# A table of slot places per batch in the second expert layer, and the first batch's last routing part moved behind a normalization

## The diff under test

It gives the table of places a dimension for the batch, so that parts 1 and 2 write and read another table than part 0, and drops the wait in `many_slots`. In the last quad it puts part 0's slots and scatter from 0.5 and 0.6 to 2.6 and 2.7, which is behind `normalize` (2.5) and the loads (2.3) in the list. `pick` and `rank` stay. No other wait is edited; L3114 stays.

```diff
-        ("where", [P, TILES, TOP_K], I32),
+        ("where", [P, BATCH, TILES, TOP_K], I32),
...
-                places = [(0.1, route["pick"]), (0.4, lambda: route["rank"](take_single, give_single)), (0.5, route["slots"])]
-                places += [(0.6, part) for part in route["scatter"]]
+                places = [(0.1, route["pick"]), (0.4, lambda: route["rank"](take_single, give_single)), (2.6, route["slots"])]
+                places += [(2.7, part) for part in route["scatter"]]
...
             def many_slots(part):
-                _, t0, n = PARTS[part]
+                b, t0, n = PARTS[part]
...
-                if part:
-                    q.wait_ge(scattered[0], "many", TILES * TOP_K - 1)
-                dve.tensor_scalar(M.where[:, t0:t0 + n, :], M.best[:, 0:n, 0:TOP_K], -1.0, None, ALU.add
+                dve.tensor_scalar(M.where[:, b, t0:t0 + n, :], M.best[:, 0:n, 0:TOP_K], -1.0, None, ALU.add
...
-                    pool.indirect_dma_start(many_x, bass.IndirectOffsetOnAxis(M.where[:, t, k:k + 1], 0),
+                    pool.indirect_dma_start(many_x, bass.IndirectOffsetOnAxis(M.where[:, b, t, k:k + 1], 0),
```

## What the kernel has to compute

```python
scores = jax.nn.sigmoid(x @ gate_w)
topk_w, topk_i = jax.lax.top_k(scores, TOP_K)                     # TOP_K = 6 of 32
topk_w = topk_w / (jnp.sum(topk_w, axis=-1, keepdims=True) + 1e-20)
act = jax.nn.silu(g) * u                                          # g, u: 96 wide per expert
routed = jnp.einsum('tef,efd,te->td', act, wd, combine)
shared = jax.nn.silu(x @ sg) * (x @ su) @ sd                      # 192 wide, for every token
return routed + shared
```

## Baseline

| | |
|---|---|
| time, median of 3 executions | 1672.91 us (1670.02 to 1682.65) |
| the profiled execution's own time | 1666.9 us |
| its span | 1665.2 us |
| mean granted TensorE clock | 0.880 of full speed |
| busy: PE, DVE, ACT, POOL | 82%, 65%, 50%, 34% of the span |
| chain that ended last, by engine | PE 56%, DVE 23%, POOL 8%, ACT 7% |

### Profiler output for the unedited kernel

One profiled execution on the slowest core, in us unless ns is written; L12 is line 12 of the kernel. 1 busy time (PEld: TensorE's weight loads), 2 busy tenths in 40 slices (PEclk: granted clock), 3 DMA queues, 4 the chain that ended last, 5 costly groups with the idle time before them and its releaser, 6 DMA issues.

```text
span 1665.2 us, 27032 instructions
## 1 busy us (share of the span) xinstructions
PE 1369.2 (82%) x10104; PEld 880.1 (53%) x10104; DVE 1083.1 (65%) x2291; ACT 830.2 (50%) x1208; POOL 570.2 (34%) x674
## 2 busy tenths in 40 slices
PE   6377755686689999799999899889999886999982
PEld 4233443342468877444444555444554353799971
DVE  7678896866553354867777566667767545455676
ACT  2466625665343343236666355566657531366660
POOL 7477344547201103110111001001110476666660
PEclk8599985987789999759999899989989877999996
DMA  2690000002211100000000000000001355577875
GB/s 88 212 353 35 1 1 1 1 1 86 72 43 64 39 17 27 16 1 1 2 2 1 1 1 1 1 1 1 2 1 64 141 197 197 166 213 211 259 260 205
DMA packets 69078, 124.36 MB, mean 75 GB/s; under 512 B 7319, under 2 KB 55127, under 8 KB 67929
## 3 DMA queue, kind: packets, MB, share of 16 engines
q1 hardware_dynamic: 56664, 85.92, 16.1%
q0 software_dynamic: 12288, 36.72, 5.9%
HBM read 60.22 MB, written 62.39 MB: 74 GB/s over the span
## 4 chain that ended last, share of the span: by engine, by line
PE 56%; DVE 23%; POOL 8%; ACT 7%; issue 4%; DMA 1%; POOLq 0%; SPq 0%; DVEq 0%; ACTq 0%
PE psum L2283 10%; PE psum L2156 9%; PE psum L2256 6%; PE psum L2466 6%; DVE probs L2837 5%; PE psum L2373 4%; PE psum L2216 4%; DVE neg_max L2819 4%; PE psum L2489 3%; PE psum L2233 3%; PE psum L2394 3%; POOL many_x L3430 3%; PE psum L337 2%; POOL probs L3368 2%; ACT probs L2579 2%
## 5 line engine op out<-in xcount | busy, mean ns | idle before, releaser
L2579 ACT ACTIVATE probs<-psum 128x1024 f32<-128x1024 f32 (+1 forms) x480 | 437.4, 945 | 269.4 <-PE psum L2270 140.6
L2819 DVE TENSOR_REDUCE neg_max<-psum 128x1 f32<-128x512 f32 (+3 forms) x768 | 380.0, 551 | 132.5 <-PE psum L2233 118.4
L2256 PE MATMUL psum<-qt,kt 32*128 32x512 f32 (+6 forms) x1152 | 242.8, 454 | 31.0 <-ACT probs L2579 10.3
L2283 PE MATMUL psum<-probs,v 128*32 128x256 f32 (+3 forms) x2048 | 187.2, 453 | 58.4 <-POOL probs L3368 42.8
L2837 DVE TENSOR_TENSOR probs<-probs 128x1024 f32<-128x1024 f32 (+1 forms) x152 | 199.9, 1372 | 45.6 <-ACT probs L2579 45.2
L2216 PE MATMUL psum<-kt,qt 32*128 32x512 f32 (+3 forms) x768 | 205.2, 458 | 19.9 <-DVE neg_max L2819 18.5
L2256 PEld LDWEIGHTS psum<-qt,kt 32*128 32x128 f32 (+1 forms) x1152 | 108.9, 199 | 192.3 <-issue 98.4
L342 POOL TENSOR_SCALAR q_rows<-neg_max 128x16 fp32r<-128x16 f32 x32 | 7.1, 221 | 539.0 <-DVE neg_max L2827 358.8
L3437 POOL DMA_INDIRECT results<-sp_y,sp_row x128 | 124.8, 975 | 64.2 <-ACT sp_y L2634 37.6
L2216 PEld LDWEIGHTS psum<-kt,qt 32*128 32x128 f32 x768 | 96.0, 197 | 46.9 <-DVE neg_max L2819 39.1
L2156 PE MATMUL psum<-ident,q_rows 128*128 128x128 f32 x384 | 67.8, 320 | 57.8 <-ACT k_rows L2508 51.1
(11 more groups left out here) (327 smaller groups left out, 2602.1 us busy)
## 6 DMA issues: line engine op xcount, KB each, us to landing
many_x<-blank SPq DMA_DIRECT2D x2, 10240.0 KB, 50.9
sp_xs<-many_x SPq DMA_DIRECT2D x64, 320.0 KB, 3.7
sp_w<-in_sparse SPq DMA_DIRECT2D x8, 1280.0 KB, 10.2
x_turned<-results SPq DMA_DIRECT2D x8, 768.0 KB, 6.4
sp_back<-results SPq DMA_DIRECT2D x8, 768.0 KB, 9.2
sorted_x<-blank SPq DMA_DIRECT2D x2, 1152.0 KB, 6.5
sorted_y<-y SPq DMA_DIRECT2D x18, 128.0 KB, 1.7
rows<-in_x SPq DMA_DIRECT2D x4, 512.0 KB, 7.0
```

What stands on the lines that cost most here:

```text
L2256: inst = pe.matmul(psum[:, base - early:base + QCH - q0], A.kt[rows, k_slot, key * P:(key + 1) * P], A.qt[rows, q_slot, c * QCH + q0 - ear ...
L2283: inst = pe.matmul(psum[32 * h:32 * h + 32, bank + q0:bank + q1], A.v_of(b)[:, key, col:col + 32], A.probs[:, slot, h, at:at + q1 - q0], s ...
L2579: act.activation(dst, view, ACT.Exp if A.softmax else ACT.Square).then_inc(exped.by(A.layer, b, quad, c, step, h0), 1)
L2819: inst = dve.tensor_reduce(A.neg_max[:, g % 2, 0 if last else 1, tile, h0 + i:h0 + i + 1], bank[:, at * P:(at + cols) * P], X_AXIS, ALU.ma ...
```

## A guess before measuring

The chain was taken as bound by POOL's 48 part 0 scatters and a late landing that DVE waits on. `shared_mult(1, 0)` coming 12.6 us earlier, against the 1672.9 median, gave 1660.3 us; range 1651 to 1669.

## On the chip

Change in run time: -0.56%.

The changed kernel took 1660.30 us, the median of 13 executions (1655.11 to 1673.49), beside 1671.32 us for 13 of the kernel before (1664.04 to 1685.38): a ratio of 0.9944 [0.9918, 0.9971], some 9.4 us; the two medians lie 11.0 us apart. The profiled execution took 1655.1 us.

What follows compares the result with a forecast made beforehand.

Steps and rivals of the forecast that it cites:

- The rival in which the gain stops at DVE: At `shared_add(0)`: PE's turning for part 2 comes no earlier, only DVE's wait shrinks, 5.3 us; 1667.6 us, chance 0.12.
- Slots behind the division: In the last quad: with the division first, PE starts 3.3 us earlier; slots and POOL's first scatter come 0.8 us later.
- L: Time at which part 0's last scatter lands, on which `shared_add(0)` waits; taken as 1377.
- the upper bound: Latest landing of part 0's last scatter: 8.2 us after its issue, 1379.1; the gain would be 10.5 us.
- the crowd: Last four loads of expert weights, busying the DMA engines around part 0's last scatter; predicted to end near 1375.7.
- the lower bound: Earliest landing of part 0's last scatter: 2.5 us after its issue, 1373.4; the gain would be 13.2 us.
- It moves as a whole: Behind `shared_mult(1, 0)`: DVE and PE hand each other work without part 0, so all of it keeps the 12.6 us.
- the fourth rival: Shared layer: PE's clock stays low through ten gate or up blocks, costing 15.7 us; 1675.4 us, chance 0.05.
- the cap of 13.0 to 15.8 us: At pair 8's load, which needs part 2's last scatter from POOL: limits any case's gain to 13.0 to 15.8 us.

Runs made afterwards that it cites:

- Run 1: Changed kernel with part 0's slots and scatter put back ahead of the normalization, table per batch and dropped wait kept; 1658.41 us, 0.9943 to the kernel before.
- run 3: Changed kernel with the last four loads of expert weights issued behind the first pairs' loads; 1656.61 us, 0.9923 to the kernel before.
- run 4: Changed kernel with `shared_add(0)` moved from ahead of `go_on` to just ahead of `shared_mult(1, 0)`; 1657.18 us, 0.9934 to the kernel before.
- run 6: Changed kernel with 68 extra matmuls, their result unread, in four of PE's gaps in the shared layer; 1654.28 us, 0.9899 to the kernel before.
- run 7: Changed kernel with the edits of run 3, run 4 and run 6 together; 1649.81 us, 0.9868 to the kernel before.
- run 8: Changed kernel with POOL holding back part 1's scatters until part 0's last one has landed; 1662.16 us, 0.996 to the kernel before.

## Review

### Why the prediction was right, and where its terms were off

**The bound and the mechanism were read rightly.** The wait at the part 1 table went, the same condition met the kernel again at `shared_add(0)`, and between them 13.1 us of work moved ahead (adding at place 59.77 for 72.90; predicted 13.2). From the add to `shared_mult(1, 0)` it took 6.2 us (79.22 - 72.99), as summed. The rival in which the gain stops at DVE fell: PE's turning and gates were ready, `shared_mult(1, 0)` found no wait in front of it in any profile of after.

**Slots behind the division** gave what was summed, 3.3 us for PE and 0.7 us more for POOL's first scatter, but nothing that the time shows. In the prediction's own sum it had a share: without it PE's work would have come 9.9 us earlier, not 13.2, and so would have bound `shared_mult(1, 0)`. Run 1 shows that order, with DVE waiting 2.37 us for PE there; at the add, which L holds, PE's earlier start was only waited off.

**L was mis-sized.** The prediction took 1377, which is place 70.7, between its bounds of 67.1 and 72.8; it measured 72.99, 71.47 and 73.23, at the upper bound. The step that failed is that the crowd would end 3.3 us earlier with the attention, near place 69.4, and L with it. The crowd's end had been read too early, from the edge of a window (1379): the last of the four loads landed 17.7 us after its issue, the maximum in the earlier trace rows, at place 74.7. After, it landed at 72.5, 70.8 and 72.9, and L came 0.3 to 0.7 us behind that. The crowd did begin earlier (the four loads at place 53.0, not 55.4), but a scatter queue that stood still at its start does not catch up before its end (run 3), and the last scatter, issued 11.8 us into it and not 8.4, was about as late as before (6.9 to 8.6 us behind its issue, 8.2 before). Nor could the 2.5 us of the lower bound speak for this stretch: the earlier trace rows has a landing time for 48 of the 96 scatters only, not for all as the prediction took it: those of parts 1 and 2, the first of them issued at 1379.34, when the crowd was all but over. The gain at `shared_mult(1, 0)` was 10.2 us in the first pair of profiles, 11.2 in the means, where 12.6 was predicted and 10.5 had been worked out for L at its upper bound. The estimate of 2.4 us that the Trainium skill's page "DMA: Bandwidth & Descriptors" (section "Anatomy of one DMA — SWDGE (gpsimd) path") gives for such a DMA agrees where the loads are away (2.6 us in run 3) and is 4.5 to 6.2 us short in the crowd.

**"It moves as a whole" failed.** Behind `shared_mult(1, 0)` the stretch to the first pair grew from 41.4 to 43.9 us in the means, so that of 11.2 us 8.7 were left there (131.3 to 122.5). This is the fourth rival's mechanism, a lower clock in the shared blocks, with about a sixth of its price: 2.5 us of 15.7, worth one or two slow gate and up blocks, not ten. (By its own numbers that rival was 1672.9 + 3.1 = 1676.0, not 1675.4.) What the prediction said against it, that the gaps there stay the same, did not hold: where DVE was late at `shared_mult(1, 0)`, PE's gap grew from 1.05 us to between 3.1 and 3.4 us. For the gaps behind, it held but was no argument about the clock: the same gap of 1.91 us stands ahead of 1.96 and of 3.62 us.

**POOL did not cap it.** It gained 6.9 us (predicted 7.1), and the first result scatter still waited 4.66 us for ACT. Only in runs 3, 4, 6, 7 and 8 was POOL without idle time in front of it, and the first pair came at most 14.1 us earlier than in the first profile of before (130.34 - 116.29), inside the cap of 13.0 to 15.8 us. Pair 8's load was late in none: in run 7 too the pairs start every 2.8 us from the third on.

**The time.** 1660.3 us were forecast against a median of 1672.9, a ratio of 0.9925; measured was 0.9944. The 12.6 us became 9.4: about 1.4 less at `shared_mult(1, 0)`, 2.5 to the clock, and 0.8 gained back behind the first pair (its cause is open). That the measured median is the forecast to the tenth is luck: the medians moved by 11.0 us where 12.6 were forecast, and the median of before was 1.6 us lower in the second comparison.

### What to carry to other kernels

Before a wait is dropped, look for the next place on the same queue that meets the same condition: the gain is at most the work between the two (13.1 us here, of which 9.4 were left in the end). A wait on a DMA is bound by the crowd in which it lands, so moving either the other loads, or the consumer behind independent work (one line in run 4), can be worth something more: either brought `shared_mult(1, 0)` 2.4 to 2.9 us forward, counted from the table for part 1. And compare stretches from a common instruction rather than from the span's start: the profiled executions here differed by 18 us ahead of the edit, twice what it gained.

### What the runs showed of the hardware

- In the crowd the two DMA queues moved equal numbers of packets (274 and 273), so the queue with small packets (3.5 KB beside 9.1 KB) moved 119 GB/s, just under the 129 that POOL issues; its last DMA of part 0 landed 6.9 to 8.6 us after its issue, 2.6 us without the loads. At the crowd's start the same queue moved no packet for 3.3 us (1356.60 to 1359.90).
- The clock of a block is not told by the gap ahead of it: 1.96 us (high level) in two profiles of one order, 3.54 to 3.62 us (low level) in three of the other, each behind 1.91 us of idle PE.
- Filler matmuls in PE's gaps, 68 of them, made the stretch from `shared_mult(1, 0)` to the first pair 4.7 us shorter (39.2 for 43.9 us): with them the clock was 1.00 there, not 0.88.
